# Expert tiles split into 16-bit halves before they are turned instead of after

**Profiler page.** One profiled execution on the slowest core, in us unless ns is written; L12 is line 12 of the kernel. 1 busy time (PEld: TensorE's weight loads), 2 busy tenths in 40 slices (PEclk: granted clock), 3 DMA queues, 4 the chain that ended last, 5 costly groups with the idle time before them and its releaser, 6 DMA issues. The chain is left out here.

```text
span 1354.5 us, 30279 instructions
## 1 busy us (share of the span) xinstructions
PE 1300.4 (96%) x7339; PEld 673.8 (50%) x7340; DVE 1099.2 (81%) x2797; ACT 750.6 (55%) x2724; POOL 706.0 (52%) x645
## 2 busy tenths in 40 slices
PE   7999999999999999999999999996599998999997
PEld 5434455555555555555555555553255553555554
DVE  5777888998998998998999999987477764676775
ACT  4766666656656656656666666663344442444442
POOL 1501223446446455455455455445577776787765
PEclk9999999999999999999999999998699998999999
DMA  9145888888978778978778977887255545777773
GB/s 324 42 160 150 186 195 184 194 183 211 234 183 192 178 181 207 243 180 194 180 181 205 247 184 190 179 165 203 57 164 164 166 141 164 236 250 253 250 246 120
DMA packets 413299, 256.18 MB, mean 189 GB/s; under 512 B 338979, under 2 KB 350307, under 8 KB 413077
## 3 DMA queue, kind: packets, MB, share of 16 engines
q1 hardware_dynamic: 385365, 180.89, 55.1%
q0 software_dynamic: 27840, 74.18, 17.0%
HBM read 111.61 MB, written 75.01 MB: 138 GB/s over the span
## 5 line engine op out<-in xcount | busy, mean ns | idle before, releaser
L1042 ACT ACTIVATE expd<-banks,less 128x77 f32<-128x77 f32 x1024 | 317.4, 329 | 176.1 <-DVE less L1149 174.9
L926 PE MATMUL banks<-arena,zT 128*128 (+1 forms) x2292 | 410.9, 338 | 0.9 <-PEq L162 0.9
L941 PE MATMUL banks<-u_sb,pT 128*128 128x512 f16 x1728 | 383.5, 380 | 2.1 <-DMA pT<-p_parts 1.4
L1899 PE MATMUL banks<-arena 128*128 x1440 | 334.6, 383 | 1.8 <-DVE arena L1977 1.7
L926 PEld LDWEIGHTS banks<-arena,zT 128*128 128x128 f16 x2292 | 218.9, 98 | 165.3 <-issue 1.3
L941 PEld LDWEIGHTS banks<-u_sb,pT 128*128 128x128 f16 x1728 | 168.7, 98 | 199.8 <-DVE x_out L1174 2.4
L1899 PEld LDWEIGHTS banks<-arena 128*128 128x128 f16 x1440 | 141.8, 98 | 148.8 <-issue 7.7
L1042 ACT ACTIVATION_READ_ACCUMULATOR expd<-banks,less 128x1 f32 x1024 | 214.4, 209 | 0.0
L1619 POOL DMA_INDIRECT table<-payload,row_i x128 | 159.8, 1248 | 60.1 <-issue 34.8
L1926 ACT CAST arena<-banks 128x512 f16<-128x512 f32 x120 | 70.2, 585 | 202.4 <-PE banks L1886 202.4
L1977 DVE TENSOR_TENSOR arena<-banks,arena 128x512 f16<-128x512 f32 x120 | 83.0, 691 | 118.1 <-ACT arena L1926 115.3
(11 more groups left out here) (185 smaller groups left out, 1658.1 us busy)
## 6 DMA issues: line engine op xcount, KB each, us to landing
comb<-x_out SPq DMA_DIRECT2D x64, 512.0 KB, 3.2
x_ln<-in_x_dram SPq DMA_DIRECT2D x64, 256.0 KB
x_res<-in_x_dram SPq DMA_DIRECT2D x64, 256.0 KB, 2.8
w_raw<-in_L_ffn_expert_w_dram SPq DMA_DIRECT2D x64, 128.0 KB, 2.3
u_dram<-u_stage SPq DMA_DIRECT2D x12, 512.0 KB, 2.8
u_sb<-u_dram SPq DMA_DIRECT2D x6, 1024.0 KB, 7.4
arena<-in_L_xattn_w_kv_dram SPq DMA_DIRECT2D x4, 1024.0 KB, 7.4
slots<-table SPq DMA_DIRECT2D x150, 2.0 KB
```

Source lines behind the costliest of these rows:

```text
L926: last = pe.matmul(scores[s][k][:, 0:n], zT[:, s, zp, t, :], m, start=(t == 0 and (zp, mp) == PRODUCTS[0]), stop=(t == DT - 1 and (zp, mp) ...
L941: last = pe.matmul(mix[:], pT[:, s, pp, k, :], u_sb[:, k, up, :], start=(k == 0 and (pp, up) == PRODUCTS[0]), stop=False)
L1042: last = act.activation(expd[:, s, h * KEYS:(h + 1) * KEYS], scores[s][k][:, at:at + KEYS], ACT.Exp, bias=less[:, s, h:h + 1], scale=1.0 / ...
L1899: last = pe.matmul(c.out_bank[s][:], yT[:, s, yp, t, :], w_of[:, bass.ds(e, 1), t, wp * D:(wp + 1) * D].rearrange("p a n -> p (a n)"), sta ...
```

**Timings so far.**

| what | value |
|---|---|
| time, median of 3 runs | 1355.31 us (1351.93 to 1358.04) |
| the profiled execution | 1356.6 us, span 1354.5 us |
| TensorE (PE) busy | 1300.4 us, 96% |
| VectorE (DVE) busy | 1099.2 us, 81% |
| ScalarE (ACT) busy | 750.6 us, 55% |
| GpSimd (POOL) busy | 706.0 us, 52% |
| TensorE busy from 1050 to 1100 us (first choice) | 50.00 us, granted clock 1.00 |
| TensorE busy from 1100 to 1150 us (into the second choice) | 42.07 us, granted clock 0.93 |
| TensorE busy from 1200 to 1250 us (second choice) | 49.99 us, granted clock 1.00 |

**Computes.**

```python
x = x + tanh(g_xattn) * xattn(layernorm(x), ctx_1024)        # x: 4 x 2048 x 512, float32
# experts, on y = layernorm(x), 8192 tokens of 512
probs = softmax(y @ gate_w.T + gate_b)                       # 10 gates
weights, selected = top_k(probs, 2)
w = weights of the true experts, divided by their sum
out = sum over the chosen experts e of  w_e * (y @ expert_w[e] + expert_b[e])
x = x + tanh(g_ffn) * out
```

**Patch.** ScalarE normalizes the gathered row twice, once with a 16-bit and once with a 32-bit result; VectorE subtracts the two to get the low half, before the turn. TensorE turns eight 16-bit blocks, high and low, into one bank, and one ScalarE operation copies all eight out. ScalarE's order in a step is now: normalize tile j+2, then copy tile j+1. VectorE splits tile j+2 after it has weighed the bias, in place of the subtraction at the start of its step.

```diff
-        self.y_hi_ready = sem("y_hi_ready")
-        self.y_lo_ready = sem("y_lo_ready")
+        self.low_ready = sem("low_ready")
+        self.halves_turned = sem("halves_turned")
...
-        yT_banks = [bank.rearrange("p (t q) -> p t q", t=DT) for bank in banks[0:TURNS]]
+        y_high = spare_room[:, R * 2 * D:R * 3 * D].rearrange("p (s d) -> p s d", s=R)
+        y_low = sb("y_low", [P, R, D], F16)
+        yT_banks = [bank.bitcast(F16).rearrange("p (l t q) -> p l t q", l=2, t=DT) for bank in banks[0:TURNS]]
...
-            def transpose_y(c, j, s):
-                pe.wait_ge(c.y_ready, j + 1)
+            def transpose_halves(c, j, s):
+                pe.wait_ge(c.low_ready, j + 1)
                 if later(j, 2):
-                    pe.wait_ge(c.y_lo_ready, j - 1)
-                for t in range(DT):
-                    last = pe.transpose(c.yT_bank[buffer(s)][:, t, :], y[:, s, t * P:(t + 1) * P], ident[:])
+                    pe.wait_ge(c.halves_turned, j - 1)
+                for half, y_half in enumerate((y_high, y_low)):
+                    for t in range(DT):
+                        last = pe.transpose(c.yT_bank[buffer(s)][:, half, t, :], y_half[:, s, t * P:(t + 1) * P], ident16[:])
                 last.then_inc(c.yT_summed, 1)
 
             def multiply(c, j, s, e, first_tiles):
-                pe.wait_ge(c.y_hi_ready, j + 1)
-                pe.wait_ge(c.y_lo_ready, j + 1)
+                pe.wait_ge(c.halves_turned, j + 1)
...
-            def high_y(c, j, s, first_tiles):
+            def keep_halves(c, j, s, first_tiles):
...
                 act.wait_ge(c.yT_summed, j + 1)
-                act.copy(yT[:, s, 0], c.yT_bank[buffer(s)][:]).then_inc(c.y_hi_ready, 1)
+                act.copy(yT[:, s], c.yT_bank[buffer(s)]).then_inc(c.halves_turned, 1)
...
+                act.activation(y_high[:, s], c.x_got[:, s, :], ACT.Identity, bias=own[:, 0:1], scale=own[:, 1:2])
                 act.activation(y[:, s, :], c.x_got[:, s, :], ACT.Identity, bias=own[:, 0:1],
                                scale=own[:, 1:2]).then_inc(c.y_ready, 1)
...
-                    if live(1):
-                        high_y(c, R * r + s + 1, (s + 1) % R, tiles)
                     if live(2):
                         normalize(c, *at(r, s, 2), tiles)
+                    if live(1):
+                        keep_halves(c, R * r + s + 1, (s + 1) % R, tiles)
...
-            def low_y(c, j, s):
-                if later(j, R):
-                    dve.wait_ge(c.expert_summed, j - R + 1)
-                dve.wait_ge(c.y_hi_ready, j + 1)
-                dve.tensor_tensor(yT[:, s, 1], c.yT_bank[buffer(s)][:], yT[:, s, 0], ALU.subtract).then_inc(c.y_lo_ready, 1)
+            def split_low(c, j, s):
+
+                dve.wait_ge(c.y_ready, j + 1)
+                dve.tensor_tensor(y_low[:, s], y[:, s, :], y_high[:, s], ALU.subtract).then_inc(c.low_ready, 1)
...
-                    if live(1):
-                        low_y(c, R * r + s + 1, (s + 1) % R)
...
                         weigh_bias(c, r, s, R * r + s, pass_experts[s])
+                    if live(2):
+                        _, place, j = at(r, s, 2)
+                        split_low(c, j, place)
                     if live(-1):
```

More of the change, by code:

```diff
@@ L1686, in __init__, with run_experts @@
         self.put = [sem(f"put{s}") for s in range(RING)]
-def run_experts(nc, ident, ones16, w_parts, slots, expert_bias, bias_in, got_rings, comb, x_final, table, listing, banks, spare_room):
+def run_experts(nc, ident, ident16, ones16, w_parts, slots, expert_bias, bias_in, got_rings, comb, x_final, table, listing, banks, spare_room):
     R = RING
@@ L1908, in step @@
                     if live(1):
-                        transpose_y(c, R * r + s + 1, (s + 1) % R)
+                        transpose_halves(c, R * r + s + 1, (s + 1) % R)
                     if live(0):
@@ L2081, in flamingo_block @@
                      stack.enter_context(nc.sbuf_tensor("two_ring", [P, RING, 2, D], F32))]
-        run_experts(nc, ident, ones16, w_parts, slots, expert_bias, bias_in, got_rings, comb, x_final, table, listing, banks, arena[:, BATCH * REGION:])
+        run_experts(nc, ident, ident16, ones16, w_parts, slots, expert_bias, bias_in, got_rings, comb, x_final, table, listing, banks, arena[:, BATCH * REGION:])
 _INS = ['x', 'ctx_1024', 'g_xattn', 'g_ffn', 'L0_xattn_ln_gamma', 'L0_xattn_ln_beta', 'L0_xattn_w_q',
```

**Estimate beforehand.** TensorE was taken to set a beat of 3.02 us per tile, unchanged. One filling (1.2 us), late gathers around the change of choice (4 us) and smaller stalls (1 us) summed to 6 us, about 1361 us, range 1353 to 1373.

**Effect.** Slower: a run takes 0.69% more time than it did.

The changed kernel takes 1364.56 us (median of 10 runs, 1362.76 to 1367.17) against 1355.33 us (median of 10, 1351.93 to 1358.51). The ratio is 1.0069, with a 95% interval of 1.0057 to 1.0081. (Ratios here are estimated from the single runs and can differ a little from the quotient of two medians.)

The account below looks back on a forecast made before the run.

Parts of the forecast that it names:

- TensorE sets the beat, and eight 16-bit turns cost what four 32-bit turns did, so it gains and loses nothing per tile: Experts' last stage: TensorE sets the 3.02 us beat; eight 16-bit turns take 0.43 us, like four 32-bit ones.
- ScalarE's 2.65 us fit into the beat: Experts' stage: two normalizations of 0.81 us and a 1.0 us copy, about 2.65 us, fit a 3.02 us beat.
- VectorE's subtraction is as long as before, and its removed wait behind the turns gives nothing: Experts' stage: subtraction stays about as long; VectorE's removed wait for ScalarE is off the path, so steady beats keep their time.
- Little slack in the second choice, 0 to 4 us of small stalls, taken as 1 us: Second choice: GpSimd is nearly full, so gathers have little slack; smaller stalls add 0 to 4 us, taken as 1 us.
- One filling of the pipeline, 1.2 us of longer normalization and copy: Start of the experts' pipeline: one filling costs 1.2 us more through the longer way from gathered row to product.
- Three or four late gathers around the change of choice, 4 us: Around the change of choice: three or four late gathers, each up to about 1.3 us more, counted as 4 us.
- Nothing outside the experts' stage: Stages before the experts' stage: the forecast said the change acts in the last stage and counted no cost elsewhere.

**Why the prediction was right in direction and range, and short by 3.6 us.**

The forecast was 1361 us, between 1353 and 1373 us. A time within 0.5% of the kernel before had a chance of 0.50, a slower one 0.42. Measured were 1364.56 us, 0.69% slower than 1355.33 us. The direction was right, but the outcome that the forecast held likeliest, no change beyond 0.5%, did not come.

**The main cause is the longer way of a gathered row to TensorE's turns, in the second choice, where the rows come late.** From the start of its normalization to its turns a row needed 0.86 us before and needs 2.32 us after: a second normalization (0.72 us from start to start) and the subtraction (0.69 us), which used to stand behind the turns. The gathers themselves were neither slower (5.2 us from issue to landing before, 5.0 us after) nor issued later (6.8 us from a gather to its tile's turns before, 8.0 us after). Rows of the second choice land about 5 us after their gather is issued, some of them 0.9 to 2 us after the turns of the tile ahead began. That used to be early enough, and now TensorE waits. The last 64 tiles take 199.05 us instead of 194.39 us, of which 0.6 us is the beat and 4.0 us are added stalls. When the second choice normalized rows that were already there, with every operation kept, the same 64 tiles took 194.34 us and the kernel 1357.62 us, 7 us less than with the change; in the profiles 4.7 us of this lie in the 64 tiles and 1.9 us at the change of choice. With one normalization taken away it took 1361.66 us, and a bit more than half of the added stalls were gone. With only a second normalization added to the kernel before, the time was 1359.48 us instead of 1355.0 us, and the stalls of those 64 tiles, in its fastest execution, 1.9 us instead of 0.7 us. With VectorE's split moved to the end of its step it took 1365.60 us, so VectorE's order is not the cause. The second normalization in the old order thus accounts for 1.2 of the 4.0 us; how the other 2.8 us divide between the subtraction ahead of the turns and the new order on ScalarE was not tried apart.

Step by step:

- *TensorE sets the beat, and eight 16-bit turns cost what four 32-bit turns did, so it gains and loses nothing per tile.* Nearly so while rows come early. Turns take 0.45 us instead of 0.437 us, and the beat 3.036 us instead of 3.026 us: 1.2 us over 120 tiles. When TensorE was spared four turns the first choice did run 6.7 us faster, as this step says. In the second choice of the changed kernel the step failed: there the same saving gained 1.25 us over the last 64 tiles (197.80 us against 199.05 us), where 14 us of turns were spared, since TensorE was waiting for rows.
- *ScalarE's 2.65 us fit into the beat.* Right: two normalizations take 0.72 us each from start to start, the copy 1.0 us as estimated, and with no late rows ScalarE still waited 0.61 us in each beat.
- *VectorE's subtraction is as long as before, and its removed wait behind the turns gives nothing.* Right in both, with 0.69 us before and after. But the step left out that the subtraction now stands ahead of the turns. The lengthening that was priced was 0.81 us of normalization and 0.45 us of copy; the part ahead of the turns, where a late row matters, is 1.46 us (2.32 less 0.86).
- *Little slack in the second choice, 0 to 4 us of small stalls, taken as 1 us.* The mechanism was right and the size was wrong: 4.0 us. This term, 3 us too small, did most to make the forecast too low. The lack of slack could have been read ahead of time, from the waits of the kernel before: in the second choice ScalarE, after its cast, waited 14 times for a row (7.3 us in total), and took these rows up 1.5 to 2.4 us after the turns ahead of them. With a beat of 3.03 us and a way of 0.86 us, 2.2 us was early enough, and 10 of them kept to it; with a way of 2.32 us a row must be taken up by 0.7 us, and all 14 are late.
- *One filling of the pipeline, 1.2 us of longer normalization and copy.* Measured 2.24 us, mostly for another reason. VectorE is busy with the tile list and then silent for 2.8 us (why, the profile doesn't show), and the first split comes only then. The first turns and copy used to be ahead of that point and are now behind it: the first products start 2.97 us after the first subtraction begins instead of 0.94 us. Another 0.78 us are products at a lower granted clock (0.58 instead of 0.71), and 0.57 us are given back because the tile list was done sooner. The second normalization has no part in it: without it the filling was still 37.33 us, against 37.35 us with the change.
- *Three or four late gathers around the change of choice, 4 us.* Not seen: tiles 46 to 56 take 42.79 us against 42.80 us. This stretch is unsteady, though. A kernel whose experts' stage is that of the kernel before took 40.24 us for it, and the changed kernel with rows that were already there 40.90 us, so a cost of about 2 us is not excluded, but no profile shows 4.
- *Nothing outside the experts' stage.* This was passed over: the attention stage ends 1.67 us later in the profiled run. See the last section.

The sum 1.67 + 2.24 + 0.43 - 0.01 + 4.66 + 0.01 is the 9.0 us of the two spans. Of the predicted 6 us, 4 were put where the profiles show no difference, and the term that mattered was put at a quarter of its size. That the total lay near is in part luck: what was put too high there made up for part of what the stalls, the filling, the beat and the attention stage added beyond their terms.

**What to carry to other kernels.**

Moving work ahead of a pipeline's bottleneck is free only while its input is early: read when the input lands within the beat, subtract the new length of the way, and do this for each stage of the kernel, since here the first choice had slack and the second had little. Saving an operation behind the bottleneck gains nothing where it already hid. When a stage waits for late data, taking work off the engine that was the bottleneck gains little (here 1.25 us of the 14 us spared over 64 tiles); it moves the wait.

**What the runs showed of the hardware.**

**A stretch of lower clock far from the change.** Between 50 and 60 us, in a stage that the change doesn't touch, TensorE's granted clock was 0.93 before and 0.69 after. In both profiles TensorE had two idle gaps of 1.27 and 1.41 us and then got the lower of its two clock levels, 1.2 instead of 2.4 GHz. Before, it had this level from about 48.0 to 51.5 us, after from about 49.3 to 56.2 us. Before:

```profile
47.98 3.86 PE L404 MATMUL banks<-arena,wq_parts 64*128 64x308 f16 x30 [1.41 <-ACT arena L521]
...
52.09 0.62 PE L430 MATMUL banks<-bias_parts,arena 1*77 1x512 f16 x2
52.64 2.00 PE L425 MATMUL banks<-wout_parts,v_block 128*128 128x512 f16 x8
```

and after, where the first six of the 30 products still ran at full pace at 47.14 us and 0.26 us of idle time followed them:

```profile
47.97 3.13 PE L404 MATMUL banks<-arena,wq_parts 64*128 64x308 f16 x24 [0.26 <-issue]
...
51.58 1.07 PE L430 MATMUL banks<-bias_parts,arena 1*77 1x512 f16 x2
52.57 3.70 PE L425 MATMUL banks<-wout_parts,v_block 128*128 128x512 f16 x8
```

The same eight products take 3.70 us instead of 2.00 us, not far from twice as long, as between the two levels. All five profiles of kernels that keep the change had the longer stretch (clock 0.62 to 0.71 from 50 to 60 us), and none of the three without (0.91 to 0.96). Their attention stages ended at 940.7 to 942.8 us and at 938.8 to 939.6 us; the latest of all had the longest stretch at the lower level, about 47.4 to 57.6 us. Longer code behind TensorE's last tile didn't bring it about, and sparing TensorE four turns a tile didn't take it away. With one profile of each kernel it is not shown that the change brings it about, and what in it would do so stays open; it is about 2 of the 9 us.

**Eight small 16-bit turns cost a little more than four 32-bit ones**, 0.45 against 0.437 us. When TensorE turned four fewer, an undisturbed beat fell from 3.036 to 2.815 us, so one costs 0.055 us. The Trainium skill has, in "TensorE: Matmul & The Clock Gate", under "Wait — 56ns, not 53.3ns?", a fixed cost of about 2.5 ns on top of the columns for each product at the full clock, 55.6 ns from start to start at 128 columns. By that rule, eight instructions pay it where four did, and the trace agrees: eight times 55.6 ns are 0.445 us.

**ScalarE's normalizations overlap.** Each is shown with 0.81 us, but the next one starts 0.72 us after the last (1171.10 and 1171.82). The Trainium skill says the same in "ScalarE: Activation LUTs", under "What ACT_TABLE_LOAD costs": operations back to back overlap by about 93 ns, and here it is 0.09 us.
